# Schedule words one group ahead, and two sum buffers, in the cell passes of a graph network on one core

**Profiler page.** The page is one execution under the profiler, slowest core; times in us unless marked ns, Lnnn a source line. Parts: engine busy times, 40 slices in busy tenths (PEclk is TensorE's granted clock), DMA queues, the critical chain, the costliest instruction groups (busy, mean ns, idle before and its releaser), DMA issues. The chain is left out here.

```text
span 8952.5 us, 265733 instructions
## 1 busy us (share of the span) xinstructions
PE 4891.5 (55%) x94327; PEld 3979.6 (44%) x94328; DVE 5244.9 (59%) x16996; ACT 1976.7 (22%) x3084; POOL 3365.2 (38%) x3400
## 2 busy tenths in 40 slices
PE   1222222224444454444466667588776877768775
PEld 1222222222344444444455555455555555545554
DVE  4434433435544554454577777667775677666776
ACT  1111111112211111111100000254323532235322
POOL 5777777772477777777500000010000000000000
PEclk8555555556666666666677777699987999869998
DMA  3222222220233333333222222211101110011101
GB/s 86 59 57 60 59 59 58 60 58 19 79 89 89 89 92 89 89 89 89 59 65 79 81 77 85 94 50 38 28 23 50 46 34 28 30 66 46 34 28 42
DMA packets 277911, 548.41 MB, mean 61 GB/s; under 512 B 81684, under 2 KB 106900, under 8 KB 274825
## 3 DMA queue, kind: packets, MB, share of 16 engines
q1 hardware_dynamic: 143124, 411.34, 14.8%
q0 software_dynamic: 107552, 114.03, 6.6%
q10 hardware_dynamic: 26656, 16.06, 0.6%
HBM read 468.81 MB, written 72.33 MB: 60 GB/s over the span
## 5 line engine op out<-in xcount | busy, mean ns | idle before, releaser
L554 POOL DMA_INDIRECT store<-table,store x3136 | 3141.3, 1002 | 1038.4 <-issue 955.1
L707 PE MATMUL ps_all<-store 128*128 128x65 bf16 (+1 forms) x18816 | 991.3, 232 | 1709.7 <-DVE store L626 1550.2
L1204 PE MATMUL ps_all<-store 128*128 128x192 bf16 x13416 | 1564.1, 261 | 514.2 <-DVEq L1294 280.9
L707 PEld LDWEIGHTS ps_all<-store 128*128 128x128 bf16 x18816 | 944.5, 124 | 1760.8 <-issue 1760.8
L1285 DVE TENSOR_SCALAR store<-lanes,turned 128x256 bf16<-128x256 bf16 x8346 | 1669.7, 280 | 50.4 <-DVE turned L1281 42.3
L1204 PEld LDWEIGHTS ps_all<-store 128*128 128x128 bf16 x13416 | 1120.8, 102 | 866.1 <-issue 826.5
L1260 ACT CAST store<-ps_all 128x768 bf16<-128x768 f32 x1350 | 1076.3, 798 | 1747.6 <-PE ps_all L1339 1701.4
L1232 POOL DMA_INDIRECT store<-table_b,spill_row x225 | 216.1, 960 | 2442.4 <-PE ps_all L1339 2287.2
L729 PE MATMUL ps_all<-wide,store 128*128 x9408 | 508.7, 235 | 813.5 <-DVE store L642 813.5
L729 PEld LDWEIGHTS ps_all<-wide,store 128*128 128x128 bf16 x9408 | 478.3, 126 | 839.1 <-issue 838.6
L682 DVE TENSOR_TENSOR store<-store 128x512 f32<-128x512 f32 x196 | 135.6, 692 | 1101.2 <-DMA store<-table,store 1101.2
(11 more groups left out here) (228 smaller groups left out, 5459.3 us busy)
## 6 DMA issues: line engine op xcount, KB each, us to landing
store<-in_dst_rows SPq DMA_DIRECT2D x196, 512.0 KB
store<-lows_d SPq DMA_DIRECT2D x75, 784.0 KB, 5.2
store<-in_edge_attr SPq DMA_DIRECT2D x196, 256.0 KB, 2.6
store<-table,store POOLq DMA_INDIRECT x3136, 2.5
store<-cells_d SPq DMA_DIRECT2D x114, 392.0 KB, 3.0
turned<-cells_d SPq DMA_DIRECT2D x111, 392.0 KB
cells_d<-store SPq DMA_DIRECT2D x75, 392.0 KB, 5.7
wide<-attr_d SPq DMA_DIRECT2D x588, 48.0 KB
```

The lines of the kernel that those rows point to most:

```text
L554: nc.gpsimd.indirect_dma_start(rows_f[:, g % SLOTS, j, :], None, table, bass.IndirectOffsetOnAxis(ap=src[:, g * TILES + j:g * TILES + j + ...
L707: last = nc.tensor.matmul(ps_pair[r % 2][:, b * width:(b + 1) * width], onehot[r % 2][b][:, j, :], value[r][:, j, i, 0:width], start=(b == ...
L1204: last = nc.tensor.matmul(to, hot[:, q, half * P:(half + 1) * P], rows[:, q, :] if q < SLOT_TILES else spill, start=(q == 0), stop=True, s ...
```

**Starting point.**

| | us |
|---|---|
| median of the runs shown | 8932.15 (8915.97 to 8933.47) |
| the profiled execution | 8954.18 |
| its span | 8952.5 |
| PE matmul busy | 4891.5 (55%) |
| DVE busy | 5244.9 (59%) |
| ACT busy | 1976.7 (22%) |
| POOL busy | 3365.2 (38%) |

**Computes.**

```python
msg = h[src]
agg = jax.ops.segment_sum(msg, dst, num_segments=n_nodes)
```

**Modification.** It touches the cell passes alone, and in them PE's and DVE's instruction streams.

- The schedule words are no longer loaded at a round's head for three cells. Each body loads the five words that the next body needs: on DVE after the compares of the next cell are issued, on PE after the sixth of seven chunks. Since the same five registers are loaded again and again, each body first takes its values out of them (`words`, `snap` without `donate`).
- The reduce raises `s_done` or `s_add_more` itself. The instruction on line 1294 and the semaphore `s_read` go; DVE waits for the reduce on the semaphore that it raises.
- `sums` becomes two buffers. First and third visits use one, second and fourth the other, and the reduces of second to fourth visits wait for one add fewer.

```diff
-            def schedule(eng, it, n):
-                regs = [eng.alloc_register(f"cell_word_{nc.next_id()}") for _ in range(n * SCHED)]
-                eng.load(regs, sched[0:1, bass.ds(it * (CELL_STEP * SCHED), n * SCHED)])
-                return [ranged(eng, regs[k:k + SCHED]) for k in range(0, n * SCHED, SCHED)]
...
             def over_rounds(eng, body):
                 rounds = CELLS // CELL_STEP
-                of = schedule(eng, 0, 1)
-                body(-1, CELL_STEP - 1, [None] * CELL_STEP + of)
+                regs = [eng.alloc_register(f"cell_word_{nc.next_id()}") for _ in range(SCHED + 1)]
+                def words():
+                    low, end, more, pairs = ranged(eng, regs[0:SCHED], False)
+                    return low, end, more, pairs, eng.snap(regs[SCHED], min_val=0, max_val=WINDOWS - 1)
+                def following(it, r):
+                    def load():
+                        eng.load(regs, sched[0:1, bass.ds(it * (CELL_STEP * SCHED) + (r + 1) * SCHED, SCHED + 1)])
+                    return load
+                eng.load(regs[SCHED:SCHED + 1], sched[0:1, 0:1])
+                body(-1, CELL_STEP - 1, [None] * SCHED + [eng.snap(regs[SCHED], min_val=0, max_val=WINDOWS - 1)],
+                     following(-1, CELL_STEP - 1))
                 with nc.Fori(0, rounds, engines=[eng.engine], hint_back_edge=True) as it:
-                    of = schedule(eng, it, CELL_STEP + 1)
                     for r in range(CELL_STEP):
-                        body(it, r, of)
+                        body(it, r, words(), following(it, r))
...
-                    def add_up(of, w, n_before, signal):
-                        reach(dve, s_add, n_before + 1)
-                        reduce_visit(of).then_inc(s_read, 1)
-                        reach(dve, s_read, n_before + 1)
-                        dve.sem_inc(signal, 1)
-                        add_visit(w).then_inc(s_add, 1)
+                    def add_up(of, w, k, added, signal, count):
+                        reach(dve, s_add, added)
+                        reduce_visit(of, k).then_inc(signal, 1)
+                        reach(dve, signal, count)
+                        add_visit(w, k).then_inc(s_add, 1)
...
                             build(k, g0 + (r + 1), low1, s_place, g0 * 2 + (2 * r + 4), s_hot)
+                            following()
...
-                        add_up(ps_first[r % 2], low, (more + low) + g, s_done)
+                        add_up(ps_first[r % 2], low, 0, (more + low) + (g0 + (r + 1)), s_done, g0 + (r + 3))
                         with dve.If(low + 1 < end):
                             reach(dve, s_sum_more, more + (low + 1))
-                            add_up(ps_extra[0], low + 1, (more + low) + (g0 + (r + 1)), s_add_more)
+                            add_up(ps_extra[0], low + 1, 1, (more + low) + (g0 + (r + 1)), s_add_more, more + (low + 3))
...
-                                add_up(ps_extra[1], w, (more + w) + g, s_add_more)
+                                add_up(ps_extra[1], w, 0, (more + w) + g, s_add_more, more + (w + 2))
...
                                 last = segment(ps_first[k], pairs_hot[k], 0, picked[k], rows_of,
                                                range(c * PICK, (c + 1) * PICK if c < n_pick - 1 else SLOTS_OF))
+                            if c == n_pick - 2 and there(it, r, 1):
+                                following()
```

More of the change, by code:

```diff
@@ L1129, in cell_pass @@
         def cell_pass(start=None, bring=False):
-            names = ("gathered", "evicted", "done", "place", "place_more", "hot", "hot_more", "sum", "sum_more", "add_more", "read", "add",
+            names = ("gathered", "evicted", "done", "place", "place_more", "hot", "hot_more", "sum", "sum_more", "add_more", "add",
                      "ones", "clear", "rest_dve", "rest_pe", "rest_own", "landed0", "landed1", "spilled", "past_in",
@@ L1138, in cell_pass @@
                 cell_sems.extend(sem(f"s_cell_{n}") for n in names)
-            (s_gathered, s_evicted, s_done, s_place, s_place_more, s_hot, s_hot_more, s_sum, s_sum_more, s_add_more, s_read, s_add,
+            (s_gathered, s_evicted, s_done, s_place, s_place_more, s_hot, s_hot_more, s_sum, s_sum_more, s_add_more, s_add,
              s_ones, s_clear, s_rest_dve, s_rest_pe, s_rest_own, *s_cell, s_spilled, s_past_in) = cell_sems
@@ L1153, in cell_pass @@
             assert at[0] <= ARENA, at
-            sums = turned[:, 0, 0:P]
+            rest_sums = turned[:, 0, 0:P]
+            sums = [rest_sums[:, k * D:(k + 1) * D] for k in range(2)]
             rest_ones, rest_diag = turned[:, 0, P:2 * P], turned[:, 0, 2 * P:3 * P]
@@ L1187, in over_rounds @@
                     for r in range(CELL_STEP):
-                        body(it, r, of)
-                of = schedule(eng, rounds, CELLS - rounds * CELL_STEP)
+                        body(it, r, words(), following(it, r))
                 for r in range(CELLS - rounds * CELL_STEP):
-                    body(rounds, r, of)
+                    body(rounds, r, words(), following(rounds, r))
             def there(it, r, k):
@@ L1207, in segment, with reduce_visit, add_visit @@
                 return last
-            def reduce_visit(of):
-                return nc.vector.tensor_reduce(sums[:, 0:D], of.rearrange("p (i d) -> p d i", i=PARTS), AX.X, ALU.add)
-            def add_visit(w):
+            def reduce_visit(of, k):
+                return nc.vector.tensor_reduce(sums[k], of.rearrange("p (i d) -> p d i", i=PARTS), AX.X, ALU.add)
+            def add_visit(w, k):
                 to = agg[:, bass.ds(w, 1), 0:D].rearrange("p o d -> p (o d)")
-                return nc.vector.tensor_tensor(to, sums[:, 0:D], to, ALU.add)
+                return nc.vector.tensor_tensor(to, sums[k], to, ALU.add)
             with nc.Block() as block:
@@ L1287, in build, with body @@
                         last.then_inc(signal, 2)
-                    def add_up(of, w, n_before, signal):
-                        reach(dve, s_add, n_before + 1)
-                        reduce_visit(of).then_inc(s_read, 1)
-                        reach(dve, s_read, n_before + 1)
-                        dve.sem_inc(signal, 1)
-                        add_visit(w).then_inc(s_add, 1)
-                    def body(it, r, of):
+                    def add_up(of, w, k, added, signal, count):
[3 more added lines that the diff above has]
+                        add_visit(w, k).then_inc(s_add, 1)
+                    def body(it, r, words, following):
                         g0 = it * CELL_STEP
                         g = g0 + r
+                        low, end, more, pairs, low1 = words
                         if there(it, r, 0):
-                            low, end, more, pairs = of[r]
                             with dve.If(low + 2 < end):
@@ L1343, in gather, with body @@
                         last.then_inc(s_gathered, 1)
-                    def body(it, r, of):
+                    def body(it, r, words, following):
                         g0 = it * CELL_STEP
                         k = r % 2
+                        low, end, more, pairs, _ = words
                         for c in range(n_pick):
@@ L1447, in past_slots @@
                                     own(nc.vector.tensor_reduce(
-                                        sums, ps_pair.rearrange("p (b i d) -> p b d i", b=2, i=PARTS), AX.X, ALU.add))
+                                        rest_sums, ps_pair.rearrange("p (b i d) -> p b d i", b=2, i=PARTS), AX.X, ALU.add))
                                     to = agg[:, bass.ds(w, 2), 0:D]
-                                    own(nc.vector.tensor_tensor(to, sums.rearrange("p (b d) -> p b d", b=2), to, ALU.add))
+                                    own(nc.vector.tensor_tensor(to, rest_sums.rearrange("p (b d) -> p b d", b=2), to, ALU.add))
                         with if_any(dve):
```

14 lines of the change are left out of this document (6 added, 8 removed).

**Outcome.** New time over old: 0.9882, so faster.

The changed kernel takes 8819.05 us (median of four runs, 8807.13 to 8837.88) against 8931.18 us for the kernel before, run beside it: a ratio of 0.9882, interval 0.987 to 0.9893. The prediction was 8829. The profiled execution took 8837.88 us with a span of 8836.2, 116.3 less than before.

The account below looks back on a forecast made before the run. The prediction took DVE's slackless chain of sequencer steps as the bound. Its terms, -46 - 95 + 51 - 33 + 20 = -103 us, took the median 8932 to 8829 us, 1.2% faster, with a range of 8775 to 8915.

Parts of the forecast that it names:

- the shared value: Second visit's wait on DVE reuses the first visit's value, saving two register steps in 185 visits: 33 us gained.
- The signal: Between reduce and add on DVE, one sequencer step of 0.09 us goes in all 516 visits: 46 us gained.
- The load off the round's head: DVE's twelve-word load leaves its chain at the head of 111 rounds, 0.854 us each: 95 us gained.
- The copies: Five register copies at each cell's start, packed in twos, 2.5 steps on average in 225 cells: 51 us lost.
- The load under the compares: DVE's five-word load in each cell, 0.60 us, hidden under the 26 queued compares: costed at nothing.
- The buffers as such: Two sum buffers ahead of DVE's reduces: nothing expected from them, as the add ends long before its wait.
- PE: PE's load in each cell makes it even with DVE in 129 one- or two-visit cells: 20 us given back.
- PE as the bound: Rival: PE takes over, its load in every cell costing five single reads, 110 us; 8919 us, chance 0.12.
- The label's case: Rival: DVE's reduces did wait for adds, so two buffers bring 104 us more; 8725 us, chance 0.06.
- the dear copies: Rival: copies at a cell's start are five single steps, 101 us, wait's value computed afresh; 8912 us, chance 0.10.
- The slower one: Rival: DVE's load waits out the compares, exposing load and steps in 225 cells, 236 us; 9065 us, chance 0.05.
- The signs of being wrong: DVE's idle time ahead of line 1281 not below 399.8 us, or PE's waits for DVE becoming DVE's for PE.

Follow-up runs that it names:

- e9: Changed kernel without the copies in every second cell, on DVE and PE (second body's words in registers of their own): 8808.55 us, 0.9874 of before.
- e5: Changed kernel with DVE's load moved from behind the compares to the head of each body: 8953.05 us, 1.0024 of before.
- e3: Changed kernel with one sum buffer, each reduce waiting for all adds before it: 8844.21 us, 0.9909 of before.
- e4: Changed kernel with its two sum buffers, but the second visit's wait value computed afresh: 8842.01 us, 0.9905 of before.
- e6: Changed kernel with PE's part undone (twelve words at a round's head, no copies), DVE keeping the change: 8792.92 us, 0.984 of before.
- e11: Changed kernel with four sum buffers, only the first visit's reduce waiting for earlier adds: 8773.38 us, 0.9837 of before.

**Why the prediction was right, point by point.**

**The mechanism** held: DVE's chain of sequencer steps was the path, and the gain is steps taken off it. Signal alone 50.2, words alone 51.8 and the shared value 23.3 make 125.3 us of the stretch, against 117.2 for all three together. I put the difference down to cells in which PE is even and which can't collect twice; that is argued, not shown. Two signs named ahead came out: 2.24 to 1.37 at a round's end (about 1.5 forecast) and 0.80 to 0.97 in a plain cell (about 1.0).

**The signal**: 46 predicted; 45.2 in DVE's idle time, 50.2 alone. The cover of the count by the reduce held.

**The load off the round's head**: 95 predicted, somewhat too low. The place operation lost 84.6 with the copies in; with 18 to 26 for these (the estimate at e9) the load was worth 103 to 111, 0.93 to 1.0 us in a round, not 0.854. Of that 0.889 is seen at the load itself, from its start to the next step (median). The uncovered load shows a larger excess over its row (0.757 for 0.599): the term left out what stands around a load, by e5 a longer step ahead of it and a step behind it that no longer joins the copies.

**The copies**: 51 predicted, mis-sized by a factor of two to three. I took the packed row in twos, two and a half steps; all five are one step, which takes in another, and cost 0.12 in a second body (e9), 18 to 26 in all cells. The prediction had them as new steps, but for one at a round's head; a step that was there joined them in all cells but three.

**The load under the compares**: 0.60 taken, 0.599 on DVE and 0.592 on PE measured, and hidden on DVE as the first round had shown. The rule weighed in the prediction, some 200 ns per register (the Trainium skill, "Runtime: NRT & Kernel Launch", "Instruction fetch mechanics"), would have made it 1.0, an estimate from that page; the rows of 0.592 to 0.599 disagree. But that page speaks of loads from HBM, and these words lie in SBUF (`sched`), so the rule was weighed outside its case.

**The shared value**: 33 predicted, 23 measured. In early cells the second reduce waits for PE anyway. **The buffers as such**: nothing predicted, nothing measured (e3 against e4).

**PE**: 20 predicted, some 35 found. DVE's waits for PE grew by 52.5. By my count about 18 of that is idle time that was DVE's own and changed its name. The part put down to the add fell by 40.4; the shared value accounts for 22 of that (127.1 in e4 against 105.2); the other 18 belong to reduces that are no longer put down to the add (219 instead of 253) and wait for PE instead. That leaves 35: 16 from PE's load and copies (e6), the rest from PE's own pace. The step that was too kind is the one that gave early cells 9.4 down to 8.85: cells of two visits went from 9.58 to 9.32, 0.26 where the forecast had 0.40 after the 0.15 given back, and most of the gain sits in those of three, 17.08 to 16.18.

Together: -85 for load and copies, -45 for the signal, -23 for the shared value and +35 for PE make -118 against my -103. Load and copies were -44 in the sum, so that their errors hid 41 us of gain; those of PE and the shared value took 25 of it back. So the mechanism was right, and that the sum came within 15 us is in part luck: terms were off by 8 to 33 us each, and their errors partly cancel. The terms are parts of the same idle time, so that they add up to the measured gain is no second proof.

**The rivals.** PE as the bound was real where I put it, and its price was low: single reads cost 163, not 110. The label's case is refuted (e4, and the waits in the trace of before); the dear copies too (e9). The slower one didn't occur; a load left open at the head of the body costs 138.6 instead of the 133 that its row gives. The signs of being wrong stayed away: the idle time ahead of the place operation fell below 399.8, and PE's waits for DVE, though down to 320.7, are still about twice DVE's for PE (160.2). The 0.45 us of steps queued behind a load under compares were not tried.

**What to carry to other kernels.**

Where an engine's idle time between short instructions is the same from cell to cell, count its sequencer's steps, take one off, and expect its length times its count, as long as no other engine is even with it, and even if the profile names a data dependency there: here a wait on a semaphore long since met still cost 0.11 us. Where the other engine is even, the time doesn't follow (e9). Here a register load of 0.60 us was free on DVE behind some 2 us of queued compares and cost 0.76 at the head of the body; on PE, which was even and had less queued, 0.28 of it stayed open. So move a load on the engine that is late and leave the other's alone. And when two engines are close to even, ask for each class of work which one is late; here the same edit was worth 0.9 us in a cell of three visits and 0.15 to 0.26 in one of one or two.

**What the runs showed of the hardware.**

- Five register copies ran as one step: 173 ns on DVE at a second body, 192 at a round's head, 95 and 110 on PE.
- Nothing hidden, a load of five words added 0.757 us to DVE's chain for a row of 0.599.
- Four loads of one word at 0.298 opened 1.55 us ahead of PE's last chunk, where one of five words at 0.592 opened 0.28: 1.27 more, where the rows differ by 0.60. Each load has an address step of its own on PE (888 of 46 ns, against 222).
- A wait already met took 0.11 us of DVE's chain (0.43 to 0.32, e11).
